# Moving the PSUM-to-SBUF copies of a layernorm prologue from VectorE to ScalarE, inside ScalarE's statistics loop

## Chip, cores and metric

One Trainium2 chip, 8 cores, each running the same program on its own 2048 of the 16384 token rows. The metric is the device time in microseconds of the slowest core. Times quoted from the trace are those of one profiled execution on its slowest core, core 5.

## What is computed

```python
def reference(data, mask, weight, bias, W, b, Wq, Wk, A, Bm):
    xn = layernorm(x)                       # x is (16384, 4096) f32, over the last axis
    bm = block_sums_32x32(mask) > 0         # 128 x 128 block mask of a 4096 x 4096 mask
    attn = xn @ (weight * expand(bm)).T + bias
    q, k = xn @ Wq.T, xn @ Wk.T             # 8 experts x 32 each
    w = softmax(sum(q * k, over 32) / sqrt(32))          # over the 8 experts
    h = xn @ A.T                            # 8 experts x 16
    ffn = xn @ W.T + b + combine(w, h, Bm)
    return x + attn + ffn
```

## The kernel before

Each core has T = 2048 tokens in 16 tiles of 128. The program has a prologue and a main stage, separated by a barrier of all engines (the block `blkpre` ends). The main stage needs everything that the prologue makes: the normalised x feature-major in bf16 (`xn_fm`, all of it kept in SBUF), the expanded block mask (`bmE_pT`) and the weighted `wh_fm`.

The prologue's first half is a loop over the 16 token tiles, spread over five engines with semaphores. A tile is handled in four quarters of 1024 features; quarter number u = 4*ti + qq.

- SyncE loads x quarter by quarter into a ring of six buffers `x_t` (L152). The load of quarter xq waits until quarter xq-6 has been normalised (`l_app`), so the third quarter of tile ti+1 is issued when the first quarter of tile ti has been normalised.
- ScalarE (L208 to L233) takes for each quarter the sum (L221) and the sum of squares (L224), both with an accumulator output; then one tiny operation that signals `l_ssq` (L226). Before the next tile it takes the square root of the variance (L214).
- VectorE (L261 to L305) waits for `l_ssq`, does ten one-column operations on the statistics (L264 to L280), waits for the square root, takes the reciprocal (L283) and normalises four quarters to bf16 in `xn_tm` (L288). Then it copies four transposed quarters from PSUM into `xn_fm` (L298). Then it does three reductions of loaded quarters of the mask (L243), which need the mask's loads.
- TensorE transposes each quarter in eight 128x128 pieces into one of two PSUM buffers `XT_ps` (L354); quarter u waits until quarter u-2 has been copied out (`l_xev`). From tile 8 on, 40 of 320 matmuls of the q/k/h projections for the first 1024 tokens ("gen", L324) follow the transposes of each tile.
- GpSimd issues the loads of the projection weights (`genring`, L192, a ring of five, gated by gen's progress, five for each of tiles 8 to 15) and of the mask (`mk_st`, L176, a ring of five, gated by the reductions). The order is fixed: after 24 quarters of the mask come the weight slices, with three or four mask quarters between each five.
- ScalarE copies the accumulated projections out of PSUM (L142) after the statistics of tiles 10, 12, 13 and 15.

The prologue's second half works off the other 80 of 128 mask quarters on VectorE while TensorE does the projections for the other 1024 tokens, whose weights come over SyncE (L391) and are cast on ScalarE (L407). Then come the softmax and the mask's expansion.

The main stage is 32 column blocks, each 256 matmuls of 128x512 (L714) with the weights of two matrices, with the transposes back and the addition of x beside them.

Of the kernel before, what the change touches and what calls it, by code (L numbers as in the profile page):

```python
# [11 lines left out]
AF = mybir.ActivationFunctionType  # L12
# [3 lines left out]
T = 2048  # L16
# [14 lines left out]
def _w(eng, sem, v):  # L31
    if v > 0:
        eng.wait_ge(sem, v)  # L33
# [6 lines left out]
def build_nc():  # L40
# [17 lines left out]
    xn_fm = nc.alloc_sbuf_tensor("xn_fm", [128, KC * T], BF16)  # L58
# [13 lines left out]
    S = {}  # L72
# [14 lines left out]
    with nc.Block() as blk:  # L87
        @blk.sync
        def _(sync):
            for h in S.values():  # L90
                sync.sem_clear(h)

    with nc.Block() as blk:
# [10 lines left out]
        def _(g):  # L104
# [23 lines left out]
    XT_ps = [prp.enter_context(nc.psum_tensor("XT_ps%d" % i, [128, THW], BF16))  # L128
             for i in range(2)]
# [3 lines left out]
    def st(sl, col):  # L133
        return stats.ap()[:, sl * 16 + col:sl * 16 + col + 1]
# [5 lines left out]
    def emit_evac(s, G, dst):  # L140
        s.wait_ge(S["g_acc"], G + 1)
        s.activation(dst, gen_ps[G % 3].ap(), AF.Identity,  # L142
                     bias=0.0, scale=1.0).then_inc(S["g_ev"], 1)
# [22 lines left out]
    def emit_mask(g, n):  # L166
        if not DO_MASK:
            return
        for _ in range(n):
            q = mq[0]  # L170
            if q >= NMQ:
                return
            mq[0] += 1
            _w(g, S["m_s1"], q - 4)
            mt, qq = q // 4, q % 4
            g.dma_start(  # L176
                mk_st.ap()[:, (q % 5) * 1024:(q % 5 + 1) * 1024],
                mask_d[mt * 128:(mt + 1) * 128, qq * 1024:(qq + 1) * 1024],
                max_dma_last_dim=8192,
            ).then_inc(S["m_mk%d" % (q % 5)], 16)  # L180

    @blkpre.gpsimd
    def _(g):
# [21 lines left out]
            emit_mask(g, 0 if u % 4 == 0 else 1)  # L205
        emit_mask(g, NMQ)

    @blkpre.scalar  # L208
    def _(s):
        for ti in range(16):  # L210
            sl = ti % 2
            if ti >= 1:
                s.wait_ge(S["l_var"], ti)
                s.activation(st((ti - 1) % 2, 9), st((ti - 1) % 2, 8), AF.Sqrt,  # L214
                             bias=0.0, scale=1.0).then_inc(S["l_sq"], 1)
            for qq in range(4):
                xq = 4 * ti + qq
                s.wait_ge(S["l_x%d" % (xq % 6)], 16 * (xq // 6 + 1))
                xa = x_t.ap()[:, (xq % 6) * 1024:(xq % 6 + 1) * 1024]
                _w(s, S["l_xq"], 8 * ti + 2 * qq)  # L220
                s.activation(xsq.ap(), xa, AF.Identity, bias=0.0, scale=1.0,  # L221
                             accum_out=st(sl, qq)).then_inc(S["l_xq"], 1)
                s.wait_ge(S["l_xq"], 8 * ti + 2 * qq + 1)
                s.activation(xsq.ap(), xa, AF.Square,  # L224
                             accum_out=st(sl, 4 + qq)).then_inc(S["l_xq"], 1)
            s.activation(st(sl, 9), st(sl, 0), AF.Identity, bias=0.0,  # L226
                         scale=1.0).then_inc(S["l_ssq"], 1)
            if DO_S1 and ti in (10, 12, 13, 15):
                emit_evac(s, {10: 0, 12: 1, 13: 2, 15: 3}[ti],
                          gen_dst_th0[{10: 0, 12: 1, 13: 2, 15: 3}[ti]])  # L230
        s.wait_ge(S["l_var"], 16)
        s.activation(st(15 % 2, 9), st(15 % 2, 8), AF.Sqrt, bias=0.0, scale=1.0)\
            .then_inc(S["l_sq"], 1)  # L233

    fc = [0]

# [2 lines left out]
    def emit_reduce(v, q):  # L239
        v.wait_ge(S["m_mk%d" % (q % 5)], 16 * (q // 5 + 1))  # L240
        mt, qq = q // 4, q % 4
        with nc.allow_low_precision(reason="0/1 mask 32-sums <=32 exact in bf16"):
            v.tensor_reduce(  # L243
                S1k.ap()[:, mt * 128 + qq * 32:mt * 128 + (qq + 1) * 32],
                mk_st.ap()[:, (q % 5) * 1024:(q % 5 + 1) * 1024]
                    .rearrange("p (a b) -> p a b", b=32),
                axis=mybir.AxisListType.X, op=ALU.add,
            ).then_inc(S["m_s1"], 1)
        mrq[0] += 1

    @blkpre.vector
    def _(v):
        def inc(instr):
            fc[0] += 1
            instr.then_inc(S["l_f"], 1)
            return fc[0]

        def wf(n):
            v.wait_ge(S["l_f"], n)

        for ti in range(16):  # L261
            sl = ti % 2
            v.wait_ge(S["l_ssq"], ti + 1)
            inc(v.tensor_tensor(st(sl, 10), st(sl, 0), st(sl, 1), op=ALU.add))  # L264
            f1 = inc(v.tensor_tensor(st(sl, 11), st(sl, 2), st(sl, 3), op=ALU.add))
            wf(f1)
            f2 = inc(v.tensor_tensor(st(sl, 12), st(sl, 10), st(sl, 11), op=ALU.add))
            wf(f2)
            inc(v.tensor_tensor(st(sl, 10), st(sl, 4), st(sl, 5), op=ALU.add))
            f3 = inc(v.tensor_tensor(st(sl, 11), st(sl, 6), st(sl, 7), op=ALU.add))  # L270
            wf(f3)
            f4 = inc(v.tensor_tensor(st(sl, 13), st(sl, 10), st(sl, 11), op=ALU.add))
            wf(f4)
            inc(v.tensor_scalar(st(sl, 14), st(sl, 12), 1.0 / D, None, op0=ALU.mult))
            f5 = inc(v.tensor_scalar(st(sl, 15), st(sl, 13), 1.0 / D, EPS,
                                     op0=ALU.mult, op1=ALU.add))
            wf(f5)
            f6 = inc(v.tensor_tensor(st(sl, 10), st(sl, 14), st(sl, 14), op=ALU.mult))
            wf(f6)
            v.tensor_tensor(st(sl, 8), st(sl, 15), st(sl, 10), op=ALU.subtract)\  # L280
                .then_inc(S["l_var"], 1)
            v.wait_ge(S["l_sq"], ti + 1)
            f7 = inc(v.reciprocal(st(sl, 10), st(sl, 9)))  # L283
            wf(f7)
            for qq in range(4):
                u = 4 * ti + qq
                _w(v, S["l_xt"], u - 3)
                v.tensor_scalar(  # L288
                    xn_tm.ap()[:, (u % 4) * 1024:(u % 4 + 1) * 1024],
                    x_t.ap()[:, (u % 6) * 1024:(u % 6 + 1) * 1024],  # L290
                    st(sl, 14), st(sl, 10),
                    op0=ALU.subtract, op1=ALU.mult,
                ).then_inc(S["l_app"], 1)
            for qq in range(4):
                u = 4 * ti + qq
                v.wait_ge(S["l_xt"], u + 1)
                kc0 = 8 * qq
                v.tensor_copy(  # L298
                    xn_fm.ap().rearrange("p (kc t) -> p kc t", t=T)
                        [:, kc0:kc0 + 8, ti * 128:(ti + 1) * 128],  # L300
                    XT_ps[u % 2].ap().rearrange("p (a b) -> p a b", a=8),
                ).then_inc(S["l_xev"], 1)
            if DO_MASK:
                for _ in range(3):
                    emit_reduce(v, mrq[0])  # L305
        for q in range(mrq[0], NMQ if DO_MASK else 0):
            emit_reduce(v, q)
# [527 lines left out]
```

## Time and profile before

| | us |
|---|---|
| median of 3 runs (2473.06 to 2854.78) | 2475.09 |
| the profiled execution's own time | 2475.12 |
| its span on core 5 (from first to last instruction) | 2473.4 |
| spans of the eight cores | 2452.6 to 2473.4 |
| the first matmul of the main stage starts at | 588.58 |
| last normalisation of the prologue's loop starts (tile 15, first quarter) at | 297.67 |
| TensorE busy | 2114.9 (86%) |
| VectorE busy | 511.0 (21%) |
| ScalarE busy | 263.7 (11%) |
| the 64 copies at L298 on VectorE, busy | 42.4 |

The shares are over the whole span; VectorE and ScalarE do most of their work in the first quarter of it, and the order of time in the prologue is read from the timeline.

### The profile page before, as it was taken

What the parts mean: (1) busy time and instruction counts of PE and PEld (TensorE: products, weight loads), DVE (VectorE), ACT (ScalarE), POOL (GpSimd) and SP (SyncE); (2) the same over time, 40 slices, a digit from 0 to 9 for tenths busy, and PEclk for the clock granted to TensorE, in tenths of its full rate; (3) what the DMA queues carried; (4) which work ended last, traced back from release to release, by engine and by line L of the source; (5) the groups of instructions that cost most, each with busy time, mean ns of one, the idle gap of its engine ahead of it and who ended that gap; (6) DMA issues with size and microseconds to landing.
All of it is one profiled execution on the core that took longest, in us unless ns stands there. A gap on an engine that the chain in (4) does not pass through costs nothing.

```text
span 2473.4 us, 24302 instructions; the slowest of 8 cores (2452.6 to 2473.4 us)
## 1 busy us (share of the span) xinstructions
PE 2114.9 (86%) x10092; PEld 997.0 (40%) x10092; DVE 511.0 (21%) x647; ACT 263.7 (11%) x408; POOL 144.7 (6%) x237
## 2 busy tenths in 40 slices
PE   1237645635999999999999999999999999999999
PEld 1223311212444444444444444444444444444444
DVE  2755565321111111111111111111111111111110
ACT  3654411200000000000000000000000000000000
POOL 1113222100000000000000000000000000000000
PEclk9997877857999999999999999999999999999999
DMA  7868999704333333333333333333333333333331
GB/s 157 214 156 173 176 168 170 151 12 89 68 69 68 68 68 69 69 69 69 71 78 80 79 83 86 70 68 68 69 68 69 69 68 68 69 68 68 69 74 46
DMA packets 227037, 220.88 MB, mean 89 GB/s; under 512 B 34160, under 2 KB 185840, under 8 KB 226800
## 3 DMA queue, kind: packets, MB, share of 16 engines
q0 software_dynamic: 57104, 106.97, 25.9%
q1 hardware_dynamic: 169824, 112.36, 15.8%
q8 instruction: 81, 1.33, 0.2%
q14 instruction: 28, 0.23, 0.0%
HBM read 292.69 MB, written 33.55 MB: 132 GB/s over the span
## 4 chain that ended last, share of the span: by engine, by line
PE 74%; ACT 1%; DMA 1%; issue 0%; DVEq 0%; ACTq 0%; POOL 0%; DVE 0%; POOLq 0%
PE ACC L714 72%; ACT stuff L738 1%; PE T_ps L649 1%; PE ACC L723 1%; DMA WT_ring<-WTb 1%; DVEq L656 0%; POOL wm_ring L661 0%; ACTq L736 0%; ACTq L33 0%; DVE out_sb L693 0%; DVEq L33 0%; DVEq L691 0%; DVEq L690 0%; POOLq L617 0%
## 5 line engine op out<-in xcount | busy, mean ns | idle before, releaser
L714 PE MATMUL ACC<-xn_fm,wm_ring 128*128 128x512 bf16 x4096 | 1219.1, 379 | 19.7 <-DMA WT_ring<-WTb 19.7
L714 PE MATMUL ACC<-xn_fm,WT_ring 128*128 128x512 bf16 x4096 | 1218.9, 379 | 0.0
L714 PEld LDWEIGHTS ACC<-xn_fm,wm_ring 128*128 128x128 bf16 x4096 | 400.9, 98 | 496.4 <-issue 20.7
L714 PEld LDWEIGHTS ACC<-xn_fm,WT_ring 128*128 128x128 bf16 x4096 | 401.0, 98 | 483.9 <-issue 1.1
L693 DVE TENSOR_TENSOR out_sb<-T_ps,x_res 128x512 f32<-128x512 f32 x128 | 82.4, 686 | 1495.8 <-PE T_ps L649 1495.8
L738 ACT ACTIVATE stuff<-ACC,biassum 128x1024 f32<-128x1024 f32 x64 | 71.3, 1114 | 1776.4 <-PE ACC L723 1776.4
L324 PE MATMUL gen_ps<-xn_fm,genring 128*128 128x512 bf16 x640 | 180.9, 446 | 92.0 <-ACT genring L407 82.2
L354 PE MATMUL XT_ps<-idbf_sb,xn_tm 128*128 128x128 bf16 x512 | 56.3, 295 | 168.3 <-DVE xn_tm L288 153.8
L679 DVE TENSOR_TENSOR wm_ring<-wm_ring,bmE_pT 128x4096 bf16<-128x4096 bf16 x32 | 141.6, 4425 | 181.1 <-DMA wm_ring<-wTb 181.1
L243 DVE TENSOR_REDUCE S1k<-mk_st 128x32 bf16<-128x1024 bf16 x128 | 153.5, 1216 | 102.3 <-DMA mk_st<-mask 101.8
L324 PEld LDWEIGHTS gen_ps<-xn_fm,genring 128*128 128x128 bf16 x640 | 67.9, 110 | 201.8 <-issue 152.7
L661 POOL DMA_DIRECT2D wm_ring<-wTb x32 | 22.3, 698 | 1846.1 <-PE ACC L723 1677.0
L354 PEld LDWEIGHTS XT_ps<-idbf_sb,xn_tm 128*128 128x128 bf16 x512 | 48.5, 136 | 177.4 <-issue 176.8
L649 PE MATMUL T_ps<-id_sb,stuff 128*128 128x128 f32 x512 | 67.2, 274 | 20.7 <-ACT stuff L738 20.7
L176 POOL DMA_DIRECT2D mk_st<-mask x128 | 69.0, 541 | 224.9 <-DVE S1k L243 223.1
L221 ACT ACTIVATE xsq<-x_t 128x1024 bf16<-128x1024 f32 x64 | 67.6, 1056 | 47.9 <-DMA x_t<-x 44.9
L649 PEld LDWEIGHTS T_ps<-id_sb,stuff 128*128 128x128 f32 x512 | 57.3, 140 | 33.6 <-issue 27.4
L224 ACT ACTIVATE xsq<-x_t 128x1024 bf16<-128x1024 f32 x64 | 67.6, 1057 | 5.9
L288 DVE TENSOR_SCALAR xn_tm<-x_t,stats 128x1024 bf16<-128x1024 f32 x64 | 47.8, 810 | 2.8 <-DVE stats L283 2.7
L298 DVE COPY xn_fm<-XT_ps 128x1024 bf16<-128x1024 bf16 x64 | 42.4, 685 | 12.1 <-PE XT_ps L354 12.1
L407 ACT ACTIVATE genring<-genst 128x512 bf16<-128x512 f32 x40 | 25.0, 629 | 150.2 <-DMA genst<-qkhTb 145.5
L559 PE MATMUL e_ps<-bmT_sb,eselrg 128*128 128x128 bf16 x32 | 8.3, 266 | 35.5 <-DMA eselrg<-Esel 33.4
(64 smaller groups left out, 225.2 us busy)
## 6 DMA issues: line engine op xcount, KB each, us to landing
x_t<-x SPq DMA_DIRECT2D x64, 512.0 KB, 6.7
mk_st<-mask POOLq DMA_DIRECT2D x128, 256.0 KB, 7.9
x_res<-x SPq DMA_DIRECT2D x64, 512.0 KB, 7.9
wm_ring<-wTb POOLq DMA_DIRECT2D x32, 1024.0 KB, 8.6
WT_ring<-WTb POOLq DMA_DIRECT2D x32, 1024.0 KB, 13.7
out<-out_sb SPq DMA_DIRECT2D x128, 256.0 KB, 13.2
genst<-qkhTb SPq DMA_DIRECT2D x40, 256.0 KB, 9.5
genring<-qkhTb POOLq DMA_DIRECT2D x40, 128.0 KB, 7.9
```

Of the source, the lines that this page charges most:

```text
L176: g.dma_start(mk_st.ap()[:, (q % 5) * 1024:(q % 5 + 1) * 1024], mask_d[mt * 128:(mt + 1) * 128, qq * 1024:(qq + 1) * 1024], max_dma_last_d ...
L221: s.activation(xsq.ap(), xa, AF.Identity, bias=0.0, scale=1.0, accum_out=st(sl, qq)).then_inc(S["l_xq"], 1)
L224: s.activation(xsq.ap(), xa, AF.Square, accum_out=st(sl, 4 + qq)).then_inc(S["l_xq"], 1)
L243: v.tensor_reduce(S1k.ap()[:, mt * 128 + qq * 32:mt * 128 + (qq + 1) * 32], mk_st.ap()[:, (q % 5) * 1024:(q % 5 + 1) * 1024] .rearrange("p ...
L288: v.tensor_scalar(xn_tm.ap()[:, (u % 4) * 1024:(u % 4 + 1) * 1024], x_t.ap()[:, (u % 6) * 1024:(u % 6 + 1) * 1024], st(sl, 14), st(sl, 10) ...
L324: mm = t.matmul(gen_ps[G % 3].ap()[:, j * 512:(j + 1) * 512], genring.ap()[:, (u % 5) * 512 + (kc % 4) * 128: (u % 5) * 512 + (kc % 4 + 1) ...
L354: mm = t.transpose(XT_ps[u % 2].ap()[:, jj * 128:(jj + 1) * 128], xn_tm.ap()[:, (u % 4) * 1024 + jj * 128: (u % 4) * 1024 + (jj + 1) * 128 ...
L649: mm = t.transpose(T_ps[th].ap()[:, j8 * 128:(j8 + 1) * 128], stuff.ap()[:, th * THW + j8 * 128:th * THW + (j8 + 1) * 128], id32_sb.ap(),)
L679: v.tensor_tensor(w_view, w_view, bmE_pT.ap().rearrange("p (kc nb) -> p kc nb", nb=128) [:, :, 4 * i:4 * i + 4].broadcast_to((128, KC, 4, ...
L693: v.tensor_tensor(out_sb.ap()[:, sj * 512:(sj + 1) * 512], T_ps[th].ap()[:, j * 512:(j + 1) * 512], x_res.ap()[:, th * THW + j * 512: th * ...
L714: mm = t.matmul(ACC[th].ap()[:, j * 512:(j + 1) * 512], ring.ap()[:, sl * D + kc * 128:sl * D + (kc + 1) * 128], xn_fm.ap()[:, kc * T + th ...
L738: s.activation(stuff.ap()[:, th * THW:(th + 1) * THW], ACC[th].ap(), AF.Identity, bias=biassum.ap()[:, nc_i:nc_i + 1], scale=1.0,).then_in ...
```

## The change

The four copies of a tile leave VectorE's loop. ScalarE does them with `activation(Identity)`: the copy of quarter qq of tile ti-1 stands right behind the squares of quarter qq of tile ti, in each of tiles 1 to 15. The four copies of tile 15 follow the last square root. Semaphores, buffers, loads and TensorE's program are as before. VectorE goes from the normalisation of a tile straight to the three mask reductions.

```diff
--- before.py
+++ after.py
@@ -204,6 +204,15 @@
             emit_slice(u)
             emit_mask(g, 0 if u % 4 == 0 else 1)
         emit_mask(g, NMQ)
+
+    def emit_xnev(s, u):
+        s.wait_ge(S["l_xt"], u + 1)
+        s.activation(
+            xn_fm.ap().rearrange("p (kc t) -> p kc t", t=T)
+                [:, 8 * (u % 4):8 * (u % 4) + 8, (u // 4) * 128:(u // 4 + 1) * 128],
+            XT_ps[u % 2].ap().rearrange("p (a b) -> p a b", a=8),
+            AF.Identity, bias=0.0, scale=1.0,
+        ).then_inc(S["l_xev"], 1)
 
     @blkpre.scalar
     def _(s):
@@ -223,6 +232,8 @@
                 s.wait_ge(S["l_xq"], 8 * ti + 2 * qq + 1)
                 s.activation(xsq.ap(), xa, AF.Square,
                              accum_out=st(sl, 4 + qq)).then_inc(S["l_xq"], 1)
+                if ti >= 1:
+                    emit_xnev(s, 4 * (ti - 1) + qq)
             s.activation(st(sl, 9), st(sl, 0), AF.Identity, bias=0.0,
                          scale=1.0).then_inc(S["l_ssq"], 1)
             if DO_S1 and ti in (10, 12, 13, 15):
@@ -231,6 +242,8 @@
         s.wait_ge(S["l_var"], 16)
         s.activation(st(15 % 2, 9), st(15 % 2, 8), AF.Sqrt, bias=0.0, scale=1.0)\
             .then_inc(S["l_sq"], 1)
+        for qq in range(4):
+            emit_xnev(s, 60 + qq)
 
     fc = [0]
 
@@ -291,15 +304,6 @@
                     st(sl, 14), st(sl, 10),
                     op0=ALU.subtract, op1=ALU.mult,
                 ).then_inc(S["l_app"], 1)
-            for qq in range(4):
-                u = 4 * ti + qq
-                v.wait_ge(S["l_xt"], u + 1)
-                kc0 = 8 * qq
-                v.tensor_copy(
-                    xn_fm.ap().rearrange("p (kc t) -> p kc t", t=T)
-                        [:, kc0:kc0 + 8, ti * 128:(ti + 1) * 128],
-                    XT_ps[u % 2].ap().rearrange("p (a b) -> p a b", a=8),
-                ).then_inc(S["l_xev"], 1)
             if DO_MASK:
                 for _ in range(3):
                     emit_reduce(v, mrq[0])
```

## Rows read from the trace of the kernel before

**Rows 1.** The page: the span, and TensorE in 40 equal slices of it

```profile
span 2473.4 us, 24302 instructions; the slowest of 8 cores (2452.6 to 2473.4 us)
PE   1237645635999999999999999999999999999999
```

**Rows 2.** Windows: each engine's busy us in a stretch, granted clock, DMA share, GB/s

```profile
100.00:150.00 50.00, 14.93 (x128) 13.03 (x128) 37.57 (x76) 33.14 (x64) 3.70 (x7) 1.00 0.75 193
350.00:400.00 50.00, 25.77 (x64) 7.80 (x64) 31.05 (x26) 6.32 (x10) 13.21 (x25) 0.73 1.02 170
```

**Rows 3.** Waits between 60 and 156 us: total us, times, longest

```profile
ACT xsq L221 <- DMA x_t<-x: 14.6, 7, 2.4
DVE stats L264 <- ACT stats L226: 12.2, 7, 2.0
```

**Rows 4.** Timeline, tile 7 to tile 8: start us, us, engine, line, [idle before]

```profile
141.94 1.06 ACT L221 ACTIVATE xsq<-x_t 128x1024 bf16<-128x1024 f32 x1
142.44 2.98 DVE L288 TENSOR_SCALAR xn_tm<-x_t,stats 128x1024 bf16<-128x1024 f32 x4 [0.18 <-DVE stats L283]
143.50 1.87 PE L354 MATMUL XT_ps<-idbf_sb,xn_tm 128*128 128x128 bf16 x16 [10.29 <-DVE xn_tm L288]
145.34 1.28 DVE L298 COPY xn_fm<-XT_ps 128x1024 bf16<-128x1024 bf16 x2
148.74 3.46 DVE L243 TENSOR_REDUCE S1k<-mk_st 128x32 bf16<-128x1024 bf16 x3
148.76 1.06 ACT L221 ACTIVATE xsq<-x_t 128x1024 bf16<-128x1024 f32 x1 [1.95 <-DMA x_t<-x]
153.54 0.19 ACT L226 ACTIVATE stats<-stats 128x1 f32<-128x1 f32 x1
156.50 2.98 DVE L288 TENSOR_SCALAR xn_tm<-x_t,stats 128x1024 bf16<-128x1024 f32 x4 [0.18 <-DVE stats L283]
```

**Rows 5.** Timeline: a copy out of PSUM on ScalarE and its follower

```profile
259.66 1.02 ACT L142 ACTIVATE bmE_pT<-gen_ps 128x1024 bf16<-128x1024 f32 x1 [5.53 <-PE gen_ps L324]
260.58 0.19 ACT L214 ACTIVATE stats<-stats 128x1 f32<-128x1 f32 x1
```

**Rows 6.** The page's groups: xcount, busy us, mean ns, idle before

```profile
L738 ACT ACTIVATE stuff<-ACC,biassum 128x1024 f32<-128x1024 f32 x64 | 71.3, 1114 | 1776.4 <-PE ACC L723 1776.4
L298 DVE COPY xn_fm<-XT_ps 128x1024 bf16<-128x1024 bf16 x64 | 42.4, 685 | 12.1 <-PE XT_ps L354 12.1
```

**Rows 7.** Timeline, ScalarE: the fourth quarter of tile 1

```profile
50.96 1.06 ACT L221 ACTIVATE xsq<-x_t 128x1024 bf16<-128x1024 f32 x1 [0.56 <-DMA x_t<-x]
```

**Rows 8.** Timeline, tile 8 to tile 9

```profile
161.88 10.34 PE L324 MATMUL gen_ps<-xn_fm,genring 128*128 128x512 bf16 x40
165.87 0.75 POOL L192 DMA_DIRECT2D genring<-qkhTb  x1 [29.66 <-PE gen_ps L324]
173.02 1.22 DVE L243 TENSOR_REDUCE S1k<-mk_st 128x32 bf16<-128x1024 bf16 x1 [10.13 <-DMA mk_st<-mask]
178.77 0.15 DVE L264 TENSOR_TENSOR stats<-stats 128x1 f32<-128x1 f32 x1
181.44 2.98 DVE L288 TENSOR_SCALAR xn_tm<-x_t,stats 128x1024 bf16<-128x1024 f32 x4 [0.18 <-DVE stats L283]
```

**Rows 9.** Timeline, tiles 12 to 15: waits for late transfers

```profile
249.17 1.06 ACT L221 ACTIVATE xsq<-x_t 128x1024 bf16<-128x1024 f32 x1 [5.90 <-DMA x_t<-x]
255.99 5.86 PE L324 MATMUL gen_ps<-xn_fm,genring 128*128 128x512 bf16 x16 [6.92 <-DMA genring<-qkhTb]
269.51 1.06 ACT L221 ACTIVATE xsq<-x_t 128x1024 bf16<-128x1024 f32 x1 [3.98 <-DMA x_t<-x]
289.93 1.06 ACT L221 ACTIVATE xsq<-x_t 128x1024 bf16<-128x1024 f32 x1 [8.31 <-DMA x_t<-x]
```

**Rows 10.** Timeline, VectorE after tile 15's statistics

```profile
297.67 2.98 DVE L288 TENSOR_SCALAR xn_tm<-x_t,stats 128x1024 bf16<-128x1024 f32 x4 [0.18 <-DVE stats L283]
303.97 5.71 DVE L243 TENSOR_REDUCE S1k<-mk_st 128x32 bf16<-128x1024 bf16 x5
```

## The prediction, made before the changed kernel ran

> **What bounds the kernel now.** I read the page first. Its row of TensorE in 40 slices [rows 1] shows two parts: from the tenth slice on TensorE is busy all the time, and before that, in the first 570 us or so, never for long. All the edits are in the first part. A barrier stands between the two, and the second part uses nothing of the change, so it takes as long as before. What the change does to the time is what it does to the moment at which the prologue ends.
>
> Next the windows over the prologue [rows 2]. Around 100 to 150 us neither VectorE (37.57 of 50 us) nor ScalarE (33.14) is full, and the DMA share is 0.75: no engine is the bound, so a chain between them must be. Around 350 to 400 us the DMA share is 1.02 and VectorE and ScalarE wait: there the transfers of mask and weights are the bound. That second stretch has a fixed amount to move (80 mask quarters and 40 weight slices, whatever the first half did), so a delay of the tile loop is passed on in full to the end.
>
> So the question is the tile loop's period. The waits of tiles 2 to 8 [rows 3] name the chain: VectorE's statistics wait for ScalarE (7 times, 12.2 us), and ScalarE waits for x (7 times, 14.6 us). VectorE is not late in this stretch; it waits for ScalarE in every tile.
>
> The timeline of one tile [rows 4] gives the period. I count from A, the start of the first normalisation (142.44 for tile 7). The first quarter is normalised after about 0.8 us, which frees a buffer and lets the third quarter of the next tile be loaded. ScalarE starts on that quarter at 148.76 = A+6.3, after 1.95 us of idle time. Two quarters take it to L226 at 153.54 (4.8 us), and from there to the next normalisation at 156.50 it is 3.0 us. Period 6.3 + 4.8 + 3.0 = 14.1 us. VectorE's copies begin at 145.34 and its reductions end at 148.74 + 3.46 = 152.2, ahead of 153.54. The work that the change takes away from VectorE isn't in this chain; it adds work to ScalarE, which is.
>
> **The change part by part.**
>
> *Removed from VectorE:* 64 copies of 685 ns, 42.4 us busy [rows 6], with the waits between them 3.4 us of a tile (145.34 to 148.74). In tiles 0 to 14 I cost this at nothing gained: VectorE's cover there is 153.54 - 152.2 = 1.3 us of waiting in the early tiles, and in the others it waits for mask quarters (below). If VectorE were late, the gain would be up to 3.4 us a tile; that is a rival.
>
> *Price of a copy on ScalarE.* No row shows just this operation (bf16 PSUM, strided output). The nearest is L142, as many elements from f32 PSUM: 1.02 us, and its follower starts 260.58 - 259.66 = 0.92 us after it [rows 5]. The dearer bound is L738, 1.114 us [rows 6], with no overlap. The cheaper bound is the price on VectorE, 0.685 us less the same 0.1 us of overlap, 0.6. I take 0.92, by the nearest row.
> The Trainium skill ("ScalarE: Activation LUTs", section "What ACT_TABLE_LOAD costs") gives 186 ns plus 0.833 ns an element for an ACTIVATE with immediate scale and bias, with about 93 ns of overlap; an estimate by that page is 1.04 us, or 0.95 in a row of others, and the sum would be about 1 us larger. L142's 1.02 agrees. The same skill ("Advanced Engine Details and Errata", section "The Read-Write Bubble") says that ScalarE is closer to PSUM and VectorE to SBUF and should be used accordingly; that would speak for the change, and with a copy at the cheaper bound the sum would be the 2490 below. The rows here say otherwise about the price, 685 ns on VectorE against 1020 on ScalarE.
>
> *Tiles 1 to 8, ScalarE.* After A (which is 0.5 us behind the start of the first sum, 141.94) a quarter takes 2.48 us (two operations, 1.24 each with the reading of the accumulator: four of them and L226 take the 4.8 above, less the overlap). First quarter done at A+1.98. The transposes of its copy's quarter start at A+1.06 (143.50) and take half of 1.87, 0.94, with the signal 1.12: the copy starts at A+2.2 and is passed at A+3.1. Second quarter to A+5.6, second copy to A+6.5. The third quarter of x was there at A+6.3: the idle 1.95 us, which covered most of the first two copies, is used up and about 0.2 is lost. Third and fourth copy stand ahead of L226 (the copy of qq = 3 is issued before it) and so wholly on the chain: 2 x 0.92 = 1.84. Period 14.1 + 0.2 + 1.84, so +2.05 us. Seven periods (tiles 1 to 8): +14.4. The first period (tile 0 to 1) has a wait of 0.56 us for the fourth quarter [rows 7] that now hides part of a copy: +1.5. Tile 8 starts 15.9 later.
>
> *Tiles 8, 9 and 10.* Here another chain is the longer one [rows 8]. Tile 8's period is 181.44 - 156.50 = 24.9 us. Gen starts at 161.88 = A+5.4, behind the tile's transposes. GpSimd, whose next instruction is a weight slice that waits for gen, issues it at 165.87, and the mask quarter that VectorE needs stands behind it in the queue and is reduced at 173.02. VectorE does the third reduction and gets to L264 at 178.77, 12 us after ScalarE was ready. What is late next with the change: the last transpose of a tile waits for the second copy (buffer of quarter u-2), which ScalarE finishes at about A+6.6 instead of VectorE at A+4.2. With 0.1 for the signal and 0.9 for eight transposes gen starts at A+7.6: +2.2 us. Queued behind are gen, GpSimd's slice, its mask quarters, the reductions, the statistics. VectorE's early finish is of no use, since it then waits longer for the mask. The pattern is the same for three tiles: +6.6.
>
> *Tile 11* (to 12) has no wait for mask and goes by ScalarE's chain again: +2.05.
>
> *Tiles 12 to 15* are under DMA pressure: x comes 5.90, 3.98 and 8.31 us after ScalarE is ready, and gen waits 6.92 us for a slice [rows 9]. These waits hide the first two copies entirely. In the period of tile 12 the late slice sets the pace, and gen's own delay of the tile before is already counted, so +0.2. For the other two the last two copies count, 1.84 each, unless slower issue relieves the DMA; I take 2.8 of the 3.7. Together +3.0 (0 to 5.9).
>
> *Tile 15 and what follows.* ScalarE does the last four copies behind its last square root, with no statistics between them, done at about A+6.3 as before. VectorE however gets to the mask reductions at A+3.0 instead of A+6.3 (303.97 - 297.67) [rows 10], with five quarters loaded, and the loads that follow start earlier in a gap of the DMA. That gives back up to 3.3 us; I take 2.5, since the weight slices, which share the transfers, don't start earlier.
>
> Sum: 1.5 + 14.4 + 6.6 + 2.05 + 3.0 - 2.5 = +25 us. The profiled execution took 2475.1, the median is 2475.1 too, so 2475 + 25 = **2500 us**, 1.0% slower (likely range by itself 2488 to 2512).
>
> Bounds. With 1.114 for a copy and no overlap, each copy is 0.19 dearer: +0.8 in nine periods (tiles 0 to 7 and 11), +0.4 in tiles 8 to 10 and in the last two, +9 in all, and +3 if tiles 12 to 15 get no relief: 2512. With 0.6 a copy the first two fit into the wait and the last two cost 1.2: -0.85 in eight periods, -0.6 in the first and in tiles 8 to 10, -1.2 in the late ones, -10 in all: 2490; with tiles 12 to 15 at nothing, 2488.
>
> **The rivals.**
>
> *Faster: VectorE is the hidden bound.* From tile 8 on, GpSimd's queue also needs the reductions. If mask loads in tiles 8 to 14 hung on the reductions, they would come 3.3 us earlier in each: 15.9 - 7 x 3.3 - 2.5 = -10, so 2465. It decides from the point at which GpSimd waits for a reduction and not for gen. Against it: the slice of rows 8 is released by TensorE 4.0 us after gen's start.
>
> *Nothing to be seen.* The loop from tile 8 on is bound by DMA volume, the delays until then are mostly made up, and the early periods lose only the 1.2 of cheap copies (9.3 for eight of them), less 2.5 at the end: about +7, 2482. For it: the late transfers of rows 9. Against it: in tiles 8 to 10 nothing but the queue order holds the mask back.
>
> *Much slower.* A copy on ScalarE costs 2 us, for its strided output say. Then the first two copies push the third quarter from A+6.3 to A+8.7 and the last two add 4: +6.4 a tile, some +90, 2565. No copy row here is dearer than 1.114.
>
> *The x loads get slower* because mask loads are now issued at A+5 rather than A+8.3, beside the last of the x loads. A microsecond for the fourth quarter is free (it is needed at A+9.9), but two or more would show: +1 in each of 11 tiles, 2511. It lies in the range.
>
> **How the numbers follow.** The forecast with its bounds and the slower x loads (2488 to 2512): 0.75. Nothing to be seen: 0.12. Faster by VectorE: 0.05. Much slower: 0.05, and 0.03 for a delay between 2512 and 2525. The range 2481 to 2516 takes in the forecast's bounds and most of the second rival. 2% is 49.5 us (about what a measurement of this kernel can tell from no change), so the forecast is within it: faster 0.02, same 0.92, slower 0.06.
>
> **What would show each step.** Copies on ScalarE of 1.0 to 1.1 us each. In tiles 1 to 8, no more wait for x at the third quarter, and a period of 16.2 us for 14.1. VectorE's wait for L226 grown to about 7 us a tile. Tile 8's first normalisation at 172 instead of 156.5. Gen's start at A+7.6 instead of A+5.4 in tiles 8 to 10. Tile 15's normalisation at about 325 instead of 297.67, and the first matmul of the main stage at 613 or 614 instead of 588.6 (the table above). The forecast is wrong if the late tiles shrink by the DMA's relief, or if the copies' price is not L142's.

## The result

The changed kernel takes 2494.7 us (median of 10 runs, as for the kernel before), the kernel before 2475.0: 1.0083 times as long, with a 95% interval of 1.0071 to 1.0095. That is 20 us or 0.8% slower, clear of noise and less than 2%. Some executions of every kernel are longer, by up to 15%, with the cores of a die at a lower granted clock; the ratios and the means of spans below are taken without them. The forecast was 2500 (2481 to 2516), so it came out 5 us too high.

The page of the changed kernel, its slowest core 3 (line numbers have moved: L210 is the copy on ScalarE, L230 and L233 are the sum and the squares, L237 the end-of-statistics signal, L301 the normalisation, L256 the reduction, L328 gen, L358 the transposes):

```profile
span 2492.5 us, 24302 instructions; the slowest of 8 cores (2472.4 to 2492.5 us)
PE 2124.2 (85%) x10092; PEld 998.3 (40%) x10092; DVE 470.5 (19%) x583; ACT 320.0 (13%) x472; POOL 145.4 (6%) x237
...
L230 ACT ACTIVATE xsq<-x_t 128x1024 bf16<-128x1024 f32 x64 | 67.2, 1051 | 16.6 <-DMA x_t<-x 16.0
...
L210 ACT ACTIVATE xn_fm<-XT_ps 128x1024 bf16<-128x1024 bf16 x64 | 64.3, 1010 | 6.9 <-PE XT_ps L358 6.8
```

VectorE lost its 42.4 us of copies [rows 6] and ScalarE took them on at 64.3 us, 1010 ns each for 685.

The waits of core 3 between 60 and 170 us (total us, times, longest), which answer to [rows 3]:

```profile
DVE stats L277 <- ACT stats L237: 49.4, 7, 8.2
PE XT_ps L358 <- ACT xn_fm L210: 18.1, 14, 2.2
...
ACT xsq L230 <- DMA x_t<-x: 2.7, 3, 1.5
```

ScalarE hardly waits for x any more (2.7 us for 14.6), VectorE waits for ScalarE 7 us a tile for 1.7. One tile of core 3 in the timeline, which answers to [rows 4] (rows of VectorE and ScalarE):

```profile
141.12 2.98 DVE L301 TENSOR_SCALAR xn_tm<-x_t,stats 128x1024 bf16<-128x1024 f32 x4 [0.18 <-DVE stats L296]
...
143.45 1.02 ACT L210 ACTIVATE xn_fm<-XT_ps 128x1024 bf16<-128x1024 bf16 x1 [0.43 <-PE XT_ps L358]
144.02 3.46 DVE L256 TENSOR_REDUCE S1k<-mk_st 128x32 bf16<-128x1024 bf16 x3
...
146.65 1.00 ACT L210 ACTIVATE xn_fm<-XT_ps 128x1024 bf16<-128x1024 bf16 x1
147.56 1.04 ACT L230 ACTIVATE xsq<-x_t 128x1024 bf16<-128x1024 f32 x1
148.50 0.19 ACT L230 ACTIVATION_READ_ACCUMULATOR xsq<-x_t 128x1 f32 x1
148.78 1.06 ACT L233 ACTIVATE xsq<-x_t 128x1024 bf16<-128x1024 f32 x1
149.75 0.19 ACT L233 ACTIVATION_READ_ACCUMULATOR xsq<-x_t 128x1 f32 x1
149.84 1.00 ACT L210 ACTIVATE xn_fm<-XT_ps 128x1024 bf16<-128x1024 bf16 x1
150.74 1.04 ACT L230 ACTIVATE xsq<-x_t 128x1024 bf16<-128x1024 f32 x1
...
151.97 1.06 ACT L233 ACTIVATE xsq<-x_t 128x1024 bf16<-128x1024 f32 x1
...
153.03 1.00 ACT L210 ACTIVATE xn_fm<-XT_ps 128x1024 bf16<-128x1024 bf16 x1
153.93 0.19 ACT L237 ACTIVATE stats<-stats 128x1 f32<-128x1 f32 x1
154.22 0.16 DVE L277 TENSOR_TENSOR stats<-stats 128x1 f32<-128x1 f32 x1 [6.74 <-ACT stats L237]
...
156.91 2.98 DVE L301 TENSOR_SCALAR xn_tm<-x_t,stats 128x1024 bf16<-128x1024 f32 x4 [0.18 <-DVE stats L296]
```

The period is 156.91 - 141.12 = 15.8 us. The third quarter starts at A+6.44 with no idle time in front of it, from there to the signal it is 153.93 - 147.56 = 6.37 us where it was 4.78, and the last 2.98 are as before.

Tile 8 on the same core, which answers to [rows 8]:

```profile
172.53 2.98 DVE L301 TENSOR_SCALAR xn_tm<-x_t,stats 128x1024 bf16<-128x1024 f32 x4 [0.18 <-DVE stats L296]
...
179.06 1.01 PE L358 MATMUL XT_ps<-idbf_sb,xn_tm 128*128 128x128 bf16 x8 [2.17 <-ACT xn_fm L210]
179.87 11.19 PE L328 MATMUL gen_ps<-xn_fm,genring 128*128 128x512 bf16 x40
...
184.04 0.75 POOL L192 DMA_DIRECT2D genring<-qkhTb  x1 [37.74 <-PE gen_ps L328]
...
190.09 1.22 DVE L256 TENSOR_REDUCE S1k<-mk_st 128x32 bf16<-128x1024 bf16 x1 [14.57 <-DMA mk_st<-mask]
...
198.81 2.98 DVE L301 TENSOR_SCALAR xn_tm<-x_t,stats 128x1024 bf16<-128x1024 f32 x4 [0.18 <-DVE stats L296]
```

The last transposes wait 2.17 us for ScalarE's second copy, gen starts at 179.87 = A+7.3 where it was A+5.4, and slice, mask and reduction follow it.

The cores differ by up to 20 us, so the steps are compared as means over the eight cores, each read from its own timeline. "A8" is the start of tile 8's first normalisation, "end" the first matmul of the main stage on `wm_ring`.

| mean of 8 cores, us | before | changed | difference | forecast |
|---|---|---|---|---|
| period of tile 0 | 19.82 | 21.47 | +1.65 | +1.5 |
| period of tiles 1 to 7, each | 14.00 | 15.92 | +1.92 | +2.05 |
| A8 | 153.7 | 168.8 | +15.1 | +15.9 |
| tiles 8 to 10, sum | 66.9 | 71.9 | +5.0 | +6.6 |
| tile 11 | 14.2 | 16.2 | +2.0 | +2.05 |
| tiles 12 to 14, sum | 56.9 | 57.7 | +0.8 | +3.0 |
| A15 | 291.7 | 314.5 | +22.8 | +27.5 |
| from A15 to the end of the prologue | 287.0 | 283.1 | -3.9 | -2.5 |
| end | 578.7 | 597.6 | +18.9 | +25 |
| span | 2464.1 | 2483.1 | +19.0 | +25 |

### The profile page after: what moved, and what is told of

Its sections match the earlier page's. It is cut to its first block, busy times and chain, and to the rows that moved or that the text cites. A ratio compares the mean times of both kernels' runs of the same rounds, so it can differ in the third digit from the quotient of the medians.

```text
span 2492.5 us, 24302 instructions; the slowest of 8 cores (2472.4 to 2492.5 us)
## 1 busy us (share of the span) xinstructions
PE 2124.2 (85%) x10092; PEld 998.3 (40%) x10092; DVE 470.5 (19%) x583; ACT 320.0 (13%) x472; POOL 145.4 (6%) x237
## 3 DMA queue, kind: packets, MB, share of 16 engines
q1 hardware_dynamic: 169824, 112.36, 15.8%
## 4 chain that ended last, share of the span: by engine, by line
PE 74%; ACT 1%; DMA 1%; issue 0%; DVEq 0%; ACTq 0%; POOL 0%; DVE 0%; POOLq 0%
PE ACC L718 71%; ACT stuff L742 1%; PE T_ps L653 1%; PE ACC L727 1%; DMA WT_ring<-WTb 1%; DVEq L660 0%; POOL wm_ring L665 0%; ACTq L740 0%; ACTq L33 0%; DVE out_sb L697 0%; DVEq L33 0%; DVEq L695 0%; DVEq L694 0%; POOLq L621 0%
## 5 line engine op out<-in xcount | busy, mean ns | idle before, releaser
L742 ACT ACTIVATE stuff<-ACC,biassum 128x1024 f32<-128x1024 f32 x64 | 71.3, 1114 | 1776.5 <-PE ACC L727 1776.4
L328 PE MATMUL gen_ps<-xn_fm,genring 128*128 128x512 bf16 x640 | 188.1, 462 | 77.5 <-ACT genring L411 74.0
L358 PE MATMUL XT_ps<-idbf_sb,xn_tm 128*128 128x128 bf16 x512 | 57.4, 289 | 188.5 <-DVE xn_tm L301 146.6
L256 DVE TENSOR_REDUCE S1k<-mk_st 128x32 bf16<-128x1024 bf16 x128 | 153.5, 1216 | 121.1 <-DMA mk_st<-mask 120.6
L328 PEld LDWEIGHTS gen_ps<-xn_fm,genring 128*128 128x128 bf16 x640 | 70.8, 114 | 191.7 <-issue 146.8
L358 PEld LDWEIGHTS XT_ps<-idbf_sb,xn_tm 128*128 128x128 bf16 x512 | 46.4, 132 | 200.8 <-issue 200.4
L653 PEld LDWEIGHTS T_ps<-id_sb,stuff 128*128 128x128 f32 x512 | 57.3, 140 | 33.7 <-issue 27.5
L230 ACT ACTIVATE xsq<-x_t 128x1024 bf16<-128x1024 f32 x64 | 67.2, 1051 | 16.6 <-DMA x_t<-x 16.0
L233 ACT ACTIVATE xsq<-x_t 128x1024 bf16<-128x1024 f32 x64 | 67.6, 1056 | 5.9
L210 ACT ACTIVATE xn_fm<-XT_ps 128x1024 bf16<-128x1024 bf16 x64 | 64.3, 1010 | 6.9 <-PE XT_ps L358 6.8
L301 DVE TENSOR_SCALAR xn_tm<-x_t,stats 128x1024 bf16<-128x1024 f32 x64 | 48.1, 815 | 2.8 <-DVE stats L296 2.6
L192 POOL DMA_DIRECT2D genring<-qkhTb x40 | 30.5, 766 | 142.2 <-PE gen_ps L328 124.8
## 6 DMA issues: line engine op xcount, KB each, us to landing
out<-out_sb SPq DMA_DIRECT2D x128, 256.0 KB, 14.2
```

Of the source, the lines that this page charges most:

```text
L210: s.activation(xn_fm.ap().rearrange("p (kc t) -> p kc t", t=T) [:, 8 * (u % 4):8 * (u % 4) + 8, (u // 4) * 128:(u // 4 + 1) * 128], XT_ps[ ...
L233: s.activation(xsq.ap(), xa, AF.Square, accum_out=st(sl, 4 + qq)).then_inc(S["l_xq"], 1)
L256: v.tensor_reduce(S1k.ap()[:, mt * 128 + qq * 32:mt * 128 + (qq + 1) * 32], mk_st.ap()[:, (q % 5) * 1024:(q % 5 + 1) * 1024] .rearrange("p ...
L328: mm = t.matmul(gen_ps[G % 3].ap()[:, j * 512:(j + 1) * 512], genring.ap()[:, (u % 5) * 512 + (kc % 4) * 128: (u % 5) * 512 + (kc % 4 + 1) ...
L358: mm = t.transpose(XT_ps[u % 2].ap()[:, jj * 128:(jj + 1) * 128], xn_tm.ap()[:, (u % 4) * 1024 + jj * 128: (u % 4) * 1024 + (jj + 1) * 128 ...
L653: mm = t.transpose(T_ps[th].ap()[:, j8 * 128:(j8 + 1) * 128], stuff.ap()[:, th * THW + j8 * 128:th * THW + (j8 + 1) * 128], id32_sb.ap(),)
```

## The experiments

From its first matmul the main stage takes 1884 to 1886 us on nearly every core of these profiles, so each is read by the same table. On six cores it took 1892 to 1914 us: two each in the profiles of the kernel with copies deferred (that execution took 2506.6 us), of the kernel before with 28 quarters, and of the one with copies deferred and four reductions.

The experiments ran in three series after the first, which holds the kernel before and the changed kernel. In the table below, the second series has the rows from the third to the sixth, the third series the next two, the fourth the last. The kernel before took 2475.0, 2479.5, 2471.5 and 2479.6 us in the four, so kernels of different series are compared by their ratios to it. The ratio goes by the slowest core. The last column is steadier: the mean of the eight cores' spans, averaged over the runs, less the same for the kernel before in that series (standard error 0.5 to 1.1 us; for the changed kernel, less the one profiled execution). The kernel before has 2464.1, 2464.2, 2458.8 and 2466.8 us there, but it was profiled in the first series alone. So beside its row, the ends of the third series are some 5 us early by their chip and those of the fourth some 3 us late.

| mean of 8 cores, us | tiles 1-7, each | A8 | tiles 8-10 | 11 | 12-14 | A15 | A15 to end | end | time, ratio to before (95%) | mean span to before's |
|---|---|---|---|---|---|---|---|---|---|---|
| before | 14.00 | 153.7 | 66.9 | 14.2 | 56.9 | 291.7 | 287.0 | 578.7 | | |
| changed | 15.92 | 168.8 | 71.9 | 16.2 | 57.7 | 314.5 | 283.1 | 597.6 | 1.0083 (1.0071 to 1.0095) | +19.1 |
| third and fourth copy deferred | 14.27 | 156.1 | 71.3 | 15.6 | 55.6 | 298.5 | 285.8 | 584.3 | 1.0024 (0.9996 to 1.0052) | +6.8 |
| changed, VectorE kept busy | 15.77 | 168.5 | 72.2 | 17.2 | 57.5 | 315.3 | 288.5 | 603.8 | 1.0106 (1.0046 to 1.0166) | +24.9 |
| before, ScalarE's work added | 15.69 | 168.0 | 67.5 | 16.6 | 57.0 | 309.1 | 286.5 | 595.5 | 1.0053 (1.0037 to 1.0070) | +16.9 |
| changed, 28 mask quarters ahead | 15.88 | 168.8 | 53.9 | 17.6 | 52.9 | 293.3 | 287.1 | 580.3 | 1.0002 (0.9991 to 1.0014) | +2.1 |
| before, 28 ahead | 14.07 | 153.6 | 49.3 | 15.9 | 62.0 | 280.7 | 288.3 | 569.1 | 1.000 (0.999 to 1.001) | -2.8 |
| deferred, 28 ahead | 14.22 | 155.2 | 50.8 | 18.5 | 51.7 | 276.3 | 284.4 | 560.6 | 0.9959 (0.9943 to 0.9975) | -12.5 |
| the same, VectorE kept busy | 14.32 | 156.3 | 51.4 | 18.7 | 56.6 | 283.0 | 291.5 | 574.5 | 0.9970 (0.9954 to 0.9985) | -6.9 |

**The deferred copies.** In ScalarE's loop:

```diff
-                if ti >= 1:
+                if ti >= 1 and qq < 2:
                     emit_xnev(s, 4 * (ti - 1) + qq)
             s.activation(st(sl, 9), st(sl, 0), AF.Identity, ...).then_inc(S["l_ssq"], 1)
+            if ti >= 1:
+                for qq in (2, 3):
+                    emit_xnev(s, 4 * (ti - 1) + qq)
```

> The changed kernel with one order altered: the third and fourth copy of a tile stand behind ScalarE's end-of-statistics signal instead of ahead of it. Theory A (ScalarE's chain: in tiles 1 to 7 and 11 the two copies ahead of the signal lengthen each period, 15.8 us against 14.1; in tiles 8 to 10 gen's later start does): the early periods go back to 14.2 to 14.5 us, tile 8's first normalisation comes 0 to 4 us after the kernel before's instead of 15 after; tiles 8 to 10 stay 1.6 us longer each, since gen waits for the second copy, which isn't moved. In all about +4 to +8 us on the kernel before, 2479 to 2483. Theory B (the loss is in slower loads of x, because the mask loads are issued earlier beside them): the periods stay near 15.8, 2492 to 2496.

Measured: 2482.8 us beside 2479.5 for the kernel before, with A8 at 156.1. The timeline of core 3 in this kernel, from one normalisation (L304) to the next:

```profile
132.31 2.98 DVE L304 TENSOR_SCALAR xn_tm<-x_t,stats 128x1024 bf16<-128x1024 f32 x4 [0.18 <-DVE stats L299]
...
142.45 1.06 ACT L233 ACTIVATE xsq<-x_t 128x1024 bf16<-128x1024 f32 x1
143.60 1.92 ACT L210 ACTIVATE xn_fm<-XT_ps 128x1024 bf16<-128x1024 bf16 x2
143.79 0.16 DVE L280 TENSOR_TENSOR stats<-stats 128x1 f32<-128x1 f32 x1 [5.12 <-ACT stats L237]
...
145.83 0.20 ACT L223 ACTIVATE stats<-stats 128x1 f32<-128x1 f32 x1 [0.31 <-DVE stats L296]
...
146.47 2.98 DVE L304 TENSOR_SCALAR xn_tm<-x_t,stats 128x1024 bf16<-128x1024 f32 x4 [0.18 <-DVE stats L299]
```

The two copies (143.60 to 145.52) lie beside VectorE's two microseconds of one-column operations, in which ScalarE had been idle. The period is 14.2 us. The mask loads are as early in this kernel as in the changed one, so the rival of slower loads of x falls: its periods would have stayed. Tiles 8 to 10 keep +4.4 of their +5.0, since gen still waits for the second copy. Tile 11, which was expected to recover too, keeps 1.4 of its 2.0 us; why isn't shown.

**VectorE kept busy.** The changed kernel, with this ahead of its reductions:

```diff
+            v.wait_ge(S["l_app"], 4 * ti + 4)
+            for qq in range(4):
+                wf(inc(v.tensor_tensor(
+                    wh_fm.ap()[:, 1024:2048],
+                    xn_tm.ap()[:, qq * 1024:(qq + 1) * 1024],
+                    xn_tm.ap()[:, qq * 1024:(qq + 1) * 1024], op=ALU.add)))
```

> The changed kernel, with VectorE kept as busy as before: after the four normalisations it does four additions of 128x1024 bf16 into a buffer that is written later anyway (about 0.66 us each with 0.1 for the signal, 3.0 us a tile, where the copies took 3.4). Theory A: VectorE waits 6.6 us a tile for ScalarE, so nothing changes in the loop's periods (15.8 us); only the last tile's head start for the mask is lost, +2 to +3.5 us on the changed kernel, 2497 to 2498. Rival (VectorE's time counts in the loop, and the removed copies had given back a part): +3.0 in each of 15 periods or in the late seven, 2515 to 2540.

Measured: 2501.5 us beside 2479.5 for the kernel before, ratio 1.0106 with a wide interval (four runs). VectorE's timeline on core 3 (L309 are the additions):

```profile
154.95 2.98 DVE L301 TENSOR_SCALAR xn_tm<-x_t,stats 128x1024 bf16<-128x1024 f32 x4 [0.18 <-DVE stats L296]
158.03 3.08 DVE L309 TENSOR_TENSOR wh_fm<-xn_tm 128x1024 bf16<-128x1024 bf16 x4
161.29 3.47 DVE L256 TENSOR_REDUCE S1k<-mk_st 128x32 bf16<-128x1024 bf16 x3 [0.17 <-DVE wh_fm L309]
167.90 0.16 DVE L277 TENSOR_TENSOR stats<-stats 128x1 f32<-128x1 f32 x1 [3.14 <-ACT stats L237]
```

The additions eat half of VectorE's wait for ScalarE and nothing else: A8 and A15 stay within 1 us of the changed kernel's. So the 42 us taken from VectorE were worth nothing in the loop. What they were worth lies behind tile 15, and is gone here (288.5 for 283.1). By the mean spans the additions cost 5.8 us (24.9 less 19.1), more than the 2 to 3.5 expected and far from the rival's 20 and more.

**ScalarE's work alone.** The kernel before, its copies on VectorE, with this behind the squares:

```diff
+                if ti >= 1:
+                    s.activation(wh_fm.ap()[:, 1024:2048], xa,
+                                 AF.Identity, bias=0.0, scale=1.0)
```

> The kernel before, whose copies stay on VectorE, with ScalarE's added work alone: in tiles 1 to 15 one more Identity pass over 128x1024 f32 behind each square, into a buffer that is written later anyway (60 of them, result unused). Theory A: early periods 15.8 us as in the changed kernel, tile 8 starts 14 to 16 us later; tiles 8 to 10 as in the kernel before (24.4, 22.7, 19.9), because gen's start hangs on VectorE's copies; the end of the loop at +16 to +20, no tail gain: 2491 to 2495. Theory B (the early periods lose by something that the copies bring, not by ScalarE's time): periods stay near 14.1, 2475 to 2478.

Measured: 2493.4 us beside 2479.5. That lies in the range, but the range was made for a kernel before of 2475; the loss itself is 14 us by the slowest core and 16.9 by the mean of the cores, for 16 to 20. A8 is at 168.0, 0.8 us from the changed kernel's, so nearly the whole loss up to tile 8 is ScalarE's time. Tiles 8 to 10 take 67.5 us, 0.6 more than before, where the changed kernel takes 5.0 more: that part isn't ScalarE's time but the place of the second copy ahead of gen. In the mean of the cores the last transposes of tile 8 start at A+7.2 in the changed kernel and with the copies deferred, and at A+5.3 here as in the kernel before. This run and the deferred copies split the change's two losses: here the early one stays and the other goes, there it is the other way round. No run moved the second copy.

**28 mask quarters ahead.** On the changed kernel, one number in GpSimd's program:

```diff
-        emit_mask(g, 24)
+        emit_mask(g, 28)
```

> The changed kernel with 28 instead of 24 quarters of the mask issued ahead of the waiting weight slices on GpSimd's queue; the total is the same. If in tiles 8 to 10 the mask quarters are late because they stand behind slices that wait for gen: tile 8's period falls from 25.9 to 16 or 17 us, tiles 9 and 10 by a few us, and the kernel gains 8 to 20 us unless the DMA takes it back, 2475 to 2487. If the transfers themselves are the bound from tile 8 on, the gain is under 3 us, 2492 to 2495.

Measured: 2480.5 us beside 2479.5. VectorE on core 3 in tile 8:

```profile
170.04 2.98 DVE L301 TENSOR_SCALAR xn_tm<-x_t,stats 128x1024 bf16<-128x1024 f32 x4 [0.18 <-DVE stats L296]
172.94 3.47 DVE L256 TENSOR_REDUCE S1k<-mk_st 128x32 bf16<-128x1024 bf16 x3
183.76 0.16 DVE L277 TENSOR_TENSOR stats<-stats 128x1 f32<-128x1 f32 x1 [7.36 <-ACT stats L237]
...
186.76 3.15 DVE L301 TENSOR_SCALAR xn_tm<-x_t,stats 128x1024 bf16<-128x1024 f32 x4 [0.18 <-DVE stats L296]
```

The reductions find their quarters loaded and VectorE waits for ScalarE again. Tiles 8 to 10 take 18 us less, and the end of the prologue comes 17 us earlier. The transfers were not the bound in tile 8; the order of GpSimd's queue was.

**The same on the kernel before.**

> The kernel before with 28 instead of 24 mask quarters ahead of the waiting slices on GpSimd's queue. On the changed kernel the same edit took tile 8's period from 25.9 to 16 us and the main stage started 17 us earlier. Theory A (a fixed cost of the queue order, apart from where the copies are): tile 8's period falls from 24.4 to about 14.5, and the main stage starts 10 to 17 us earlier than before: 2462 to 2469. If the kernel before is nearer to the DMA's limit than the changed one, the gain is smaller, 2470 to 2476.

Measured: 2469.6 us beside 2471.5 of this series, ratio 1.000. Tiles 8 to 10 gain 17.6 us as they should, but tile 11 loses 1.7 and tiles 12 to 14 lose 5. The profile's end is 9.6 us earlier than the kernel before's, but that one comes from the first series; in this series' runs the kernel before is itself 5.3 us shorter by its mean span, and the gain is 2.8 us. The expectation of 10 to 17 us was missed. Where the rest of the 17.6 goes isn't shown, since the kernel before wasn't profiled in this series. Core 4 around tile 14's normalisation at 258.59:

```profile
251.48 3.46 DVE L243 TENSOR_REDUCE S1k<-mk_st 128x32 bf16<-128x1024 bf16 x3
...
253.24 0.55 POOL L176 DMA_DIRECT2D mk_st<-mask  x1 [18.43 <-DVE S1k L243]
...
258.59 2.98 DVE L288 TENSOR_SCALAR xn_tm<-x_t,stats 128x1024 bf16<-128x1024 f32 x4 [0.18 <-DVE stats L283]
...
269.44 1.29 DVE L298 COPY xn_fm<-XT_ps 128x1024 bf16<-128x1024 bf16 x2 [7.88 <-PE XT_ps L354]
...
272.28 3.46 DVE L243 TENSOR_REDUCE S1k<-mk_st 128x32 bf16<-128x1024 bf16 x3
...
274.04 0.55 POOL L176 DMA_DIRECT2D mk_st<-mask  x1 [16.20 <-PE gen_ps L324]
274.57 0.76 POOL L192 DMA_DIRECT2D genring<-qkhTb  x1
...
279.54 9.65 PE L324 MATMUL gen_ps<-xn_fm,genring 128*128 128x512 bf16 x32 [5.88 <-DMA genring<-qkhTb]
```

VectorE stands 7.88 us in front of a copy, since TensorE has gen before the transposes; the reductions stand behind the copies, GpSimd's next mask quarter behind a reduction, and the next weight slices behind that, for which gen then waits 5.88 us. The row at 274.04 names gen as what released it. The program lets this load wait for a reduction, and it starts 1.76 us after the first of the three does (272.28); the load at 253.24 starts just as long after the reductions of 251.48 and names them, so I take the reduction for the releaser here too.

**Deferred copies and 28 ahead.**

> The changed kernel with both edits: third and fourth copy behind the end-of-statistics signal, and 28 mask quarters ahead of the slices. Theory A: early periods 14.3, tile 8's 14.5 to 16, so the gain of the one edit adds to the other's: about +6 - 15 on the kernel before, 2464 to 2470. With gen no longer holding the mask in tile 8, the copies' place on ScalarE costs little, and it comes out within 3 us of the kernel before with 28.

Measured: 2459.0 us, ratio 0.9959 (0.9943 to 0.9975): faster than the kernel before. It is below the range of 2464 to 2470, which was made for a kernel before of 2475; against this series' 2471.5 the gain is 10 to 12.5 us where 5 to 11 were expected. The other half of the expectation failed: it comes out 10 us under the kernel before with 28, not within 3. The two ran in the same series, 2459.0 against 2469.6, so with the mask ahead the copies are better on ScalarE, as long as two of them are deferred: with all four ahead of the signal the ratio is 1.0002, the same as with the copies on VectorE. Tiles 12 to 14 take 51.7 us for 62.0. In VectorE's timeline of core 4 the reductions stand right behind the normalisation and don't wait for TensorE:

```profile
252.64 2.98 DVE L304 TENSOR_SCALAR xn_tm<-x_t,stats 128x1024 bf16<-128x1024 f32 x4 [0.18 <-DVE stats L299]
255.53 3.47 DVE L259 TENSOR_REDUCE S1k<-mk_st 128x32 bf16<-128x1024 bf16 x3
```

**The same with VectorE kept busy** (the additions shown above).

> The run with the deferred copies and 28 mask quarters ahead, with VectorE kept busy by four additions ahead of the reductions (3.0 us a tile). Theory C (once the mask runs ahead of the slices, GpSimd's queue waits for VectorE's reductions, and the slices behind the mask with it, so that VectorE's relief counts): tiles 12 and 14 grow towards the 23 and 26 us of the kernel before with 28, and the main stage starts 5 to 10 us later than without the additions, 2464 to 2469. Rival (VectorE's time still doesn't count; the gain over the kernel before with 28 has another source, such as the order of the loads): only the tail's 3 us, 2460 to 2462.

Measured: 2472.5 us beside 2479.6, ratio 0.9970 (0.9954 to 0.9985) against 0.9959 (0.9943 to 0.9975). Tiles 12 to 14 grow by 4.9 us in the profile, as theory C says, but by half of what it asked, and the intervals of the ratios overlap; the two ran on different chips. By the mean spans the additions cost 5.6 us (12.5 less 6.9, error about 1), at the low end of theory C's 5 to 10 and above the rival's 3; but on the changed kernel, where they cost nothing in the loop, they cost 5.8. An estimate of where they fall here: the kernel with four reductions, run on both chips (below), comes 3.6 us later to A15 on this one and takes 4.8 longer behind it; of the 6.7 and 7.1 us seen here that leaves some 3 in the loop and 2 behind it. That leans towards theory C at half its size. Whether VectorE's time counts in this loop stays open. The additions delay the reductions by 3 us but don't make them wait for TensorE, as the copies do; that the waiting in front of the copies is what costs 10 us in the kernel before with 28 fits all three profiles and isn't proved by them.

**More reductions in the early tiles.** VectorE's room and the DMA's in tiles 0 to 7 were used for one or two more mask quarters a tile:

```diff
-                for _ in range(3):
+                for _ in range(4 if ti < 8 else 3):
                     emit_reduce(v, mrq[0])
```

with 36 quarters ahead of the slices for four reductions, 44 for five.

> The changed kernel with third and fourth copy behind the signal, four instead of three mask reductions a tile in tiles 0 to 7, and 36 mask quarters ahead of the slices. VectorE has the room (it waits over 6 us a tile), the DMA share was 0.75. Theory: 8 quarters fewer are left for the stretch behind the loop, at 1.9 us each, so up to 15 us beyond the run with 28; early periods 14.3 to 15. 2450 to 2462. If the DMA is the limit already, 2462 to 2470.

> The kernel before with the same: four mask reductions a tile in tiles 0 to 7, 36 quarters ahead of the slices, copies on VectorE. VectorE's 1.3 us of waiting in a tile just takes one more reduction of 1.15 us, so early periods of 14.1 to 14.6, and about the same time as the run with the copies on ScalarE, 2450 to 2460. If the copies' place is worth something once VectorE has more to do, this one is slower than the other by 3 us or more.

> Deferred copies on ScalarE, five mask reductions a tile in tiles 0 to 7, 44 quarters ahead of the slices. If the DMA has room left in the early tiles, 8 quarters fewer than in the run with four are left at the end, up to 15 us: 2440 to 2448. If it is the limit there (4 loads of x and 5 of mask in 14 us), the early periods grow to 15 to 17 and the gain is 0 to 5 us: 2450 to 2456.

> The same kernel as the run with deferred copies and four reductions, a second time with more rounds: 0.992 to 0.995 of the kernel before.

| us | series | tiles 1-7, each | A15 | A15 to end | end | median | ratio to before (95%) | mean span to before's |
|---|---|---|---|---|---|---|---|---|
| deferred copies, 4 | third | 14.62 | 280.0 | 273.5 | 553.5 | 2455.1 | 0.9935 (0.9916 to 0.9955) | -19.5 |
| the same again | fourth | 14.70 | 283.6 | 278.3 | 561.9 | 2462.6 | 0.9915 (0.9890 to 0.9940) | -20.7 |
| copies on VectorE, 4 | third | 14.84 | 288.1 | 277.8 | 566.0 | 2613.8 (2468.3 the lowest of four) | none | -5.8 (two runs) |
| deferred copies, 5 | fourth | 15.38 | 286.6 | 267.7 | 554.3 | 2453.1 | 0.9892 (0.9863 to 0.9922) | -26.4 |

The kernel with five is the fastest seen, 1.1% faster than the kernel before. The stretch behind the loop shrinks as fewer quarters are left, by 10.9 us for the first eight (284.4 to 273.5, both of the third series) and by 10.6 for the next (278.3 to 267.7, both of the fourth), and the early periods pay part of it back: 14.22 to 14.62 each in the third series, 14.70 to 15.38 in the fourth. The fifth reduction lands between its two theories: periods as if the DMA were the limit (15 to 17 expected), and yet a gain of 5.7 us by the mean spans.

The four timed runs of the kernel with the copies on VectorE and four reductions spread from 2468 to 2770 us, so there is no ratio. By its profile its end is 12 us later than that of its neighbour in the same series, with 64.2 us in tiles 12 to 14 for 53.3, where about the same time was expected. The repeated kernel's end differs by 8 us between two chips, 4.8 of them behind A15, and so does the kernel before in its runs (2458.8 and 2466.8); its two ratios' intervals overlap, the second just under the 0.992 to 0.995 expected. Profile ends of different series can't be compared to better than these 8 us.

## Why the prediction was right

*The bound.* Right. The chain ScalarE, statistics, normalisation, next load of x sets the early periods; VectorE isn't in it. The runs with ScalarE's work alone and with VectorE kept busy show both halves. A delay of the loop is passed on to the end, as forecast: with ScalarE's work alone A15 moves by 17.4 us and the end by 16.8.

*The price of a copy.* Right in the row, 1010 ns against L142's 1020. A copy's cost on the chain was a little less than the 0.92 taken. In the tile above a quarter with a copy takes 150.74 - 147.56 = 3.18 us where a quarter takes 2.48 without one, so 0.70. The sum of a quarter waits for the squares of the last (both write `xsq`), 0.28 us from one accumulator read to the next operation (148.50 to 148.78), and a copy in between starts 0.09 us after the read (149.75 to 149.84) and hides the rest. The fourth copy, ahead of the signal, costs its full 0.9.
The Trainium skill ("ScalarE: Activation LUTs", section "What ACT_TABLE_LOAD costs") gave 1.04 us as an estimate for the copy; the trace agrees, 1.00 to 1.03.

*Tiles 0 to 7.* Right, +15.1 for +15.9, and partly by two errors that offset each other. In the mean of the cores the stretch from the third quarter to the next A grew by 1.53 us a tile (7.85 to 9.38) where 1.84 was forecast, which is that price. The third quarter itself starts 0.39 us later after A (6.15 to 6.54) where 0.2 was.

*Tiles 8 to 10.* Right in its mechanism: gen's start moved by 2.0 us (A+7.34 for A+5.38, forecast A+7.6), and the sum was 5.0 for 6.6. That this is the queue's order and not a lack of DMA the runs with 28 quarters show: the same three tiles take 53.9 us there.

*Tile 11.* As forecast.

*Tiles 12 to 14.* The term that was sized wrong most: +0.8 for +3.0, still within its bounds of 0 to 5.9. ScalarE's waits for x gave more room than I took: on the core shown they are 16.0 us in the whole changed kernel, and in the periods of tiles 12 to 14 they fall from 17.0 to 8.1 us in the mean of the cores. How much of that is copies filling the wait, and how much is transfers that come sooner when a tile takes longer, isn't separated. The prediction had named a relief of the late tiles as a sign of being wrong, and in this term it was.

*After tile 15.* -3.9 for -2.5, a little over the 3.3 that I gave as its bound; the scatter between cores of one kernel is 4 to 6 us here, so each mean is known to about 2 and the difference to 2.5. VectorE began its reductions at once:

```profile
318.03 3.04 DVE L301 TENSOR_SCALAR xn_tm<-x_t,stats 128x1024 bf16<-128x1024 f32 x4 [0.18 <-DVE stats L296]
320.99 5.71 DVE L256 TENSOR_REDUCE S1k<-mk_st 128x32 bf16<-128x1024 bf16 x5
```

*The sum.* The terms missed the same way, 0.8 + 1.6 + 2.2 + 1.4, and that makes the 6 us between +25 and +19. The prediction also took 2% for about what a measurement of this kernel can tell from no change; the interval here is 0.24% wide.

*The rivals.* "Faster by VectorE" was wrong in this kernel, as the additions show; once the mask is loaded ahead and two copies are deferred, the copies on ScalarE do pay, 2459.0 against 2469.6 in one series. The chain named for it there, mask loads that hang on the reductions, is the one in the rows of the kernel before with 28. "Nothing to be seen" would have given +7; the late tiles did absorb some of their delay, but A15 came 22.8 us later. "Slower loads of x" fell with the deferred copies. "Much slower" fell with the copy's row.

## What to carry to other kernels

An engine with an 11% share over the whole span can still be the one on the chain, and one with 21% can be free; look at which of them waits for which in the stretch that the change touches. When work moves to the engine on the chain, put it where that engine waits for somebody: two copies moved behind the signal took back 12.7 us of the 15.1 lost in the early tiles. A fixed issue order on one queue couples loads that have nothing to do with each other; here one number in it was worth nearly as much as the whole change cost, and little on the kernel before (2.8 us). A chip can be 8 us faster than another with the same kernel, so take the comparison kernel's profile on the chip of the experiment.

## What was not expected

- The cost of an operation on ScalarE depended on what stands around it: 0.70 us between two dependent passes, 0.90 ahead of the signal, 1.00 to 1.03 in its own row.
- The gain of a better queue order turned up on the kernel whose copies are on ScalarE (17 us by the profile's end, ratio 1.0083 to 1.0002) and not in the timed runs of the other (1.000). There tiles 11 to 14 gave back 7 of the 17.6 us, and where the rest went isn't shown.
